# A mixer's MLP products in fp32r with high and low parts, bias rows as additions, expert weights loaded later

## The edit

The two MLP products take three fp32r passes each (high x high, high x low, low x high). W1 and W2 are split once ahead of the first sweep. ScalarE evicts y and every gelu twice (whole and high part), VectorE subtracts for the low part. The bias rows bo and b2 are spread over the partitions once, by a product, and added by VectorE. The first residual addition now has the bias with it. The expert weights are loaded after the mixer instead of in its second sweep. Tiles are moved to make room.

```diff
+        with ExitStack() as early:
+            w1_h, w2_h = lb("w1_h", [P, KF, HID], F32R), lb("w2_h", [P, HM, D], F32R)
+            g_l = lb("g_l", [P, HM, CW], F32R)
+            b_whole = lb("b_whole", [P, 2, CW])
+            y_l = [lb(f"y_l{b}", [P, KF, CW], F32R) for b in (0, 1)]
+        with nc.sbuf_tensor("ew_s", [P, EW, D], F32) as ew_s:
+            pass
+        ew_l = sb("ew_l", [P, EW, D], F32R)
...
@@ scalar
             act.wait_ge(params, 16 * N_PARAMS)
+            act.wait_ge(zeroed, 16 * 5)
+            for to, of in ((w1_h, w1_s), (w2_h, w2_s)):
+                copy(to[:, :, :], of[:, :, :]).then_inc(mix_w_high, 1)
...
+            def mlp_split(n, w, half, high, of, func, **k):
+
+                if not (isinstance(n, int) and n < 2):
+                    act.wait_ge(mlp_low, n - 1)
+                nc.scalar.activation(b_whole[:, half, 0:w], of, func, **k)
+                return nc.scalar.activation(high, of, func, **k).then_inc(mlp_high, 1)
+
             def y_evac(i, b):
                 act.wait_ge(y_T, i + 1)
                 for f in range(KF):
-                    ins = nc.scalar.activation(yT[b][:, f, :], ps[:, 2 + f, :], ACT.Identity,
-                                               scale=lnp[:, 2, f:f + 1], bias=lnp[:, 3, f:f + 1])
-                ins.then_inc(yT_ready, 1)
+                    mlp_split(i * B_SPLITS + f, CW, f, y_h[b][:, f, :], ps[:, 2 + f, :], ACT.Identity,
+                              scale=lnp[:, 2, f:f + 1], bias=lnp[:, 3, f:f + 1])
 
             def gelus(i, w, m0, m1):
                 for m in range(m0, m1):
                     act.wait_ge(hid_ps, i * HM + m + 1)
-                    nc.scalar.activation(gT[:, m, 0:w], ps[:, 4 + m % 4, 0:w], ACT.Gelu,
-                                         bias=b1_s[:, m:m + 1]).then_inc(hid_ready, 1)
+                    mlp_split(i * B_SPLITS + KF + m, w, m % 2, g_h[:, m, 0:w], ps[:, 4 + m % 4, 0:w], ACT.Gelu,
+                              bias=b1_s[:, m:m + 1])
+                    act.wait_ge(mlp_high, i * B_SPLITS + KF + m + 1)
+                    act.sem_inc(hid_ready, 1)
...
             with act.Fori(LOAD_FROM // 2, FULL // 2 - 1) as it:
                 for b in (0, 1):
-                    load_experts(it * 2 + b - LOAD_FROM)
                     b_step(it * 2 + b, b, it)
...
             act.dma_start(cx[:, :, :], x_rows(xm_rows, 0)).then_inc(cx_in, 16)
+            for part in range(LOADS):
+                load_experts(part)
             act.wait_ge(ew_loaded, 16 * LOADS)
@@ tensor
+            for k, row_ in enumerate((bo_row, b2_row)):
+                ins = mm(ps[:, 4 + k, 0:D], ones[0:1, :], row_[0:1, :], start=True, stop=True)
+            ins.then_inc(row_ps, 1)
+            pe.wait_ge(row_read, 1)
             norm_ahead(pe, a_first, a_step)
             pe.wait_ge(kv_masked, 1)
+            pe.wait_ge(mix_w_low, 2)
...
                     for f in range(KF):
-                        mm(tile(0, j), qT[:, f, j * P:(j + 1) * P], kvw[:, f, :], start=f == 0, stop=False)
-                    ins = mm(tile(0, j), ones[0:1, :], bo_row[0:1, :], start=False, stop=True)
+                        ins = mm(tile(0, j), qT[:, f, j * P:(j + 1) * P], kvw[:, f, :], start=f == 0, stop=f == KF - 1)
...
                     for k in range(KF):
-                        ins = mm(ps[:, 4 + m % 4, 0:w], w1_s[:, k, m * P:(m + 1) * P], yT[b][:, k, 0:w], start=k == 0, stop=k == KF - 1)
+                        wh, wl = w1_h[:, k, c], w1_l[:, k, c]
+                        mm(o, wh, y_h[b][:, k, 0:w], start=k == 0, stop=False)
+                        mm(o, wh, y_l[b][:, k, 0:w], start=False, stop=False)
+                        ins = mm(o, wl, y_h[b][:, k, 0:w], start=False, stop=k == KF - 1)
                     ins.then_inc(hid_ps, 1)
 
             def down(i, b, j0, j1, nt):
                 if j0 == 0:
+                    pe.wait_ge(mlp_low, (i + 1) * B_SPLITS)
                     pe.wait_ge(hid_ready, (i + 1) * HM + 1)
                 for j in range(j0, j1):
+                    o, c = tile(6, j), slice(j * P, (j + 1) * P)
                     for m in range(HM):
-                        mm(tile(6, j), gT[:, m, j * P:(j + 1) * P], w2_s[:, m, :], start=m == 0, stop=False)
-                    ins = mm(tile(6, j), ones[0:1, :], b2_row[0:1, :], start=False, stop=True)
+                        wh, wl = w2_h[:, m, :], w2_l[:, m, :]
+                        mm(o, g_h[:, m, c], wh, start=m == 0, stop=False)
+                        mm(o, g_h[:, m, c], wl, start=False, stop=False)
+                        ins = mm(o, g_l[:, m, c], wh, start=False, stop=m == HM - 1)
...
             def b_step(i, b, it):
-                pe.wait_ge(yT_ready, i + 2)
+                pe.wait_ge(mlp_low, i * B_SPLITS + KF)
                 hidden(i, b, CW, 0, 2)
@@ vector
+            v.wait_ge(row_ps, 1)
+            V.tensor_copy(bo_b[:, :], ps[:, 4, 0:D])
+            V.tensor_copy(b2_b[:, :], ps[:, 5, 0:D]).then_inc(row_read, 1)
+            for n_, (w_, h_, l_) in enumerate(((w1_s, w1_h, w1_l), (w2_s, w2_h, w2_l))):
+                v.wait_ge(mix_w_high, n_ + 1)
+                V.tensor_tensor(l_[:, :, :], w_[:, :, :], h_[:, :, :].bitcast(F32), ALU.subtract).then_inc(mix_w_low, 1)
             norm_ahead(v, a_first, a_step)
...
+            def mlp_lows(i, w, m0, m1):
+                for m in range(m0, m1):
+                    v.wait_ge(mlp_high, i * B_SPLITS + KF + m + 1)
+                    V.tensor_tensor(g_l[:, m, 0:w], b_whole[:, m % 2, 0:w], g_h[:, m, 0:w].bitcast(F32), ALU.subtract).then_inc(mlp_low, 1)
+
+            def y_lows(i, b):
+                for f in range(KF):
+                    v.wait_ge(mlp_high, i * B_SPLITS + f + 1)
+                    V.tensor_tensor(y_l[b][:, f, :], b_whole[:, f, :], y_h[b][:, f, :].bitcast(F32), ALU.subtract).then_inc(mlp_low, 1)
+
-            def q_softmax(i, b):
+            def q_softmax(i, b, lows):
...
                 V.tensor_tensor(e, q, qmax[:, :].unsqueeze(2).to_broadcast([P, groups, HD]), ALU.subtract).then_inc(q_shift, 1)
+                lows()
                 v.wait_ge(q_exp, i + 1)
...
             def attended(i, b):
+                v.wait_ge(bn_in[b], (i + 2 - b) * 8)
+                link(V.tensor_tensor(xb_n[b][:, :, :], xb_n[b][:, :, :], bo_b[:, :].unsqueeze(1).to_broadcast([P, CT, D]), ALU.add))
                 v.wait_ge(at_ps, i + 1)
-                v.wait_ge(bn_in[b], (i + 2 - b) * 8)
                 link(V.tensor_tensor(h[b][:, :, :], rows(0), xb_n[b][:, :, :], ALU.add))
...
                 link(V.tensor_tensor(xo, xo, h[b][:, 0:nt, :], ALU.add))
+                link(V.tensor_tensor(xo, xo, b2_b[:, :].unsqueeze(1).to_broadcast([P, nt, D]), ALU.add))
                 v.wait_ge(mlp_ps, i + 1)
                 V.tensor_tensor(xo, xo, rows(6, nt), ALU.add).then_inc(xo_ready, 1)
 
-            def b_next(i, b):
-                q_softmax(i, b)
+            def b_next(i, b, lows):
+                q_softmax(i, b, lambda: lows(0, HM // 2))
+                lows(HM // 2, HM)
                 attended(i, b)
                 y_norm(i, b)
+                y_lows(i, b)
```

More of the change, by code:

```diff
@@ L38 @@
 SPLITS = 2 * EXP + 1
+B_SPLITS = KF + HM
 BN_EPS = 1e-3
@@ L133, in build @@
             swaps = [eb(f"swaps{b}", [P, LIST // 2], U8) for b in (0, 1)]
-            units = eb("units", [P, UNITS, 2, UNIT])
             zeros = eb("zeros", [P, KF * CW])
@@ L148, in build, with lb @@
             place_i, part_f, row_f = eb("place_i", [P, UNITS], I32), eb("part_f", [P, UNITS]), eb("row_f", [P, UNITS])
-            adr, row_i = eb("adr", [P, UNITS], I32), eb("row_i", [P, UNITS], I32)
-        ew_l = sb("ew_l", [P, EW, D])
+            row_i = eb("row_i", [P, UNITS], I32)
+            units, adr = eb("units", [P, UNITS, 2, UNIT]), eb("adr", [P, UNITS], I32)
+        with ExitStack() as early:
+            def lb(name, shape, dt=F32):
+                return early.enter_context(nc.sbuf_tensor(name, shape, dt))
+            w1_h, w2_h = lb("w1_h", [P, KF, HID], F32R), lb("w2_h", [P, HM, D], F32R)
[5 more added lines that the diff above has]
+        ew_l = sb("ew_l", [P, EW, D], F32R)
         ring = sb("ring", [P, RING, D])
@@ L160, in build @@
             wx_s, wo_s = mb("wx_s", [P, KF, D]), mb("wo_s", [P, KF, D])
-            w1_s, w2_s = mb("w1_s", [P, KF, HID]), mb("w2_s", [P, HM, D])
+            with nc.sbuf_tensor("w1_s", [P, KF, HID], F32) as w1_s, nc.sbuf_tensor("w2_s", [P, HM, D], F32) as w2_s:
+                pass
+            w1_l, w2_l = mb("w1_l", [P, KF, HID], F32R), mb("w2_l", [P, HM, D], F32R)
             bdq = mb("bdq", [P, P])
@@ L177, in build @@
             h = [mb(f"h_mix{b}", [P, CT, D]) for b in (0, 1)]
-            yT = [mb(f"yT{b}", [P, KF, CW]) for b in (0, 1)]
-            gT = mb("gT", [P, HM, CW])
+            y_h = [mb(f"y_h{b}", [P, KF, CW], F32R) for b in (0, 1)]
+            bo_b, b2_b = mb("bo_b", [P, D]), mb("b2_b", [P, D])
```

(43 more changed lines are left out.)

## The computation

```
xn = layernorm(x)
gnn = segment_sum(edge_weight * xn[src], dst)          # 100000 edges
h = linear_no_attn(layernorm(xn)*w + b) + xn           # the mixer's attention, ends in "@ Wo.T + bo"
y = gelu((layernorm(h)*w2 + b2_) @ W1.T + b1)          # W1 is 1024 x 256
mix = y @ W2.T + b2 + h                                # W2 is 256 x 1024
x = x + gnn + mix
out = x + experts(layernorm(x))                        # 8 experts, 3 products of 256 x 256 each, softmax shares
```

## The kernel as it stood

| what | value |
|---|---|
| median of three runs | 2669.81 us |
| profiled execution, its span | 2671.39 us, 2669.6 us |
| PE, DVE, ACT, POOL busy, share of the span | 81%, 51%, 39%, 51% |
| granted clock of TensorE, mean | 0.953 |
| second sweep, one chunk (L807 of one chunk to the next: 738.66 to 779.90) | 41.24 us |
| in it, first hidden product to first gelu (723.04 to 728.78) | 5.74 us |
| in it, a gelu of 128x512 (L583) | 0.69 us |
| in it, the exponential of the softmax (L561), and a table load of ScalarE | 1.06 us, 1.28 us |
| in it, a VectorE addition of 128x1024 (L1259, L1261) | 1.22 us |
| expert phase: an eviction to fp32r (L660), a subtraction to a low part (L1354) | 763 ns, 672 ns |
| an expert weight load (L625, 6 of 1.05 MB), issue to landing, median | 6.2 us |
| split of the expert weights: high parts (L649), after the mixer | 983.70 to 996.28 us |

### Its profile

The page is one execution under the profiler, slowest core; times in us unless marked ns, Lnnn a source line. Parts: engine busy times, 40 slices in busy tenths (PEclk is TensorE's granted clock), DMA queues, the critical chain, the costliest instruction groups (busy, mean ns, idle before and its releaser), DMA issues.

```text
span 2669.6 us, 36569 instructions
## 1 busy us (share of the span) xinstructions
PE 2170.8 (81%) x10173; PEld 1630.7 (61%) x10174; DVE 1369.6 (51%) x3272; ACT 1042.4 (39%) x1622; POOL 1369.9 (51%) x1340
## 2 busy tenths in 40 slices
PE   0002886999999985799889989899899989898998
PEld 0001554566666654577777767777777767776787
DVE  9997773222333224445454545454555545554555
ACT  5433562323334240333343333333334333343456
POOL 4994777700002017565656565656565656565620
PEclk9999997999999997799999999999999999999999
DMA  3001331212214113333333333333333333333340
GB/s 100 0 0 41 121 112 61 59 50 79 89 52 126 43 45 104 87 82 93 84 92 83 94 87 89 87 95 87 90 90 95 85 86 87 91 89 88 89 54 10
DMA packets 137224, 206.71 MB, mean 77 GB/s; under 512 B 47004, under 2 KB 100624, under 8 KB 136976
## 3 DMA queue, kind: packets, MB, share of 16 engines
q0 software_dynamic: 55072, 131.06, 18.3%
q10 hardware_dynamic: 57228, 66.83, 7.7%
q1 hardware_dynamic: 24804, 7.30, 1.2%
HBM read 175.57 MB, written 29.00 MB: 77 GB/s over the span
## 4 chain that ended last, share of the span: by engine, by line
PE 68%; DVE 12%; DMA 7%; issue 5%; ACT 5%; POOL 2%; DVEq 1%; ACTq 0%; SPq 0%; POOLq 0%
PE ps L884 16%; PE ps L913 7%; PE ps L840 7%; PE ps L832 6%; PE ps L914 6%; PE ps L915 6%; DMA ring<-xn_rows,gather_idx 6%; PE ps L939 3%; PE ps L940 3%; PE ps L941 3%; PE ps L814 2%; DVE wts L1125 2%; DVE wts L1126 2%; POOL ring L355 2%; PE ps L815 1%
## 5 line engine op out<-in xcount | busy, mean ns | idle before, releaser
L355 POOL DMA_INDIRECT ring<-xn_rows,gather_idx x992 | 977.0, 985 | 1055.4 <-PE ps L884 460.9
L884 PE MATMUL ps<-ring,select 128*128 x1976 | 535.8, 428 | 160.6 <-SPq L414 144.6
L659 ACT ACTIVATE whole<-ps,bn_t,bn_s 128x512 f32<-128x512 f32 (+1 forms) x416 | 320.3, 770 | 746.5 <-PE ps L915 477.3
L884 PEld LDWEIGHTS ps<-ring,select 128*128 128x128 f32 x1976 | 388.5, 209 | 285.3 <-issue 221.9
L1354 DVE TENSOR_TENSOR h_l<-whole,h_h 128x512 fp32r<-128x512 f32 (+1 forms) x416 | 275.8, 672 | 259.2 <-ACT h_h L660 257.8
L1311 DVE TENSOR_SCALAR select<-iota,row_of,recs 128x128 f32<-128x128 f32 x988 | 296.1, 350 | 219.0 <-PE ps L884 187.0
L660 ACT ACTIVATE h_h<-ps,bn_t,bn_s 128x512 fp32r<-128x512 f32 (+1 forms) x416 | 317.6, 763 | 0.0
L338 POOL DMA_INDIRECT edge_table<-units,adr x233 | 226.6, 972 | 103.2 <-issue 77.3
L939 PE MATMUL ps<-ew_h,h_h 128*128 128x256 f32 x784 | 221.5, 283 | 4.7 <-DVE x L1347 4.7
L940 PE MATMUL ps<-ew_l,h_h 128*128 128x256 f32 x784 | 219.1, 279 | 0.0
L941 PE MATMUL ps<-ew_h,h_l 128*128 128x256 f32 x784 | 218.6, 279 | 0.0
(11 more groups left out here) (217 smaller groups left out, 3067.8 us busy)
## 6 DMA issues: line engine op xcount, KB each, us to landing
ring<-xn_rows,gather_idx POOLq DMA_INDIRECT x992, 2.8
xa<-in_x ACTq DMA_DIRECT2D x26, 512.0 KB, 3.6
xn_rows<-xa_n ACTq DMA_DIRECT2D x13, 512.0 KB, 3.0
xmid<-xmT ACTq DMA_DIRECT2D x13, 512.0 KB, 2.7
xmT<-xmid ACTq DMA_DIRECT2D x13, 512.0 KB, 6.1
xa_n<-xn_rows ACTq DMA_DIRECT2D x13, 512.0 KB, 5.8
cx<-xm_rows ACTq DMA_DIRECT2D x13, 512.0 KB, 4.8
xm_rows<-xa ACTq DMA_DIRECT2D x12, 512.0 KB, 3.4
```

The costliest lines, as they stand in the source:

```text
L355: pool.indirect_dma_start(ring[:, j, :], None, xn_rows, bass.IndirectOffsetOnAxis(ap=gather_idx[:, half, j % HALF:j % HALF + 1], axis=0),) ...
L659: nc.scalar.activation(whole[:, half, 0:w], src_, func, **k)
L884: mm(ps[:, 6, 0:D], select[:, t, :], ring[:, bass.ds((q % (RING // GT)) * GT + t, 1), :], start=False, stop=False).then_inc(tiles_used, 1)
```

## Timing with the edit

Run time went up by 1.4%.

The changed kernel took 2710.43 us (median of four runs, 2700.04 to 2715.39) against 2670.84 us before (2669.16 to 2680.06): a ratio of 1.0136, 95% interval 1.0098 to 1.0174. It is slower by 1.4%. (The time before is here the median of four runs.) The span of the profiled execution grew from 2669.6 to 2707.1 us.

A forecast was written before the change was run, and what follows sets the result against it. The prediction took TensorE to bound the second sweep before, and a chain through ScalarE and VectorE after. Twelve chunks (28 us), the weight split (9) and the late load (18) were added, giving 2725 us, between 2672 and 2772.

The forecast's parts named there:

- TensorE bounds the sweep before and would need only 30 us a chunk after: Mixer's second sweep: TensorE busy 41.20 of 41.2 us a chunk before; 30.3 us needed after, though the sweep would not follow.
- this saving: Second sweep's products: three fp32r passes take 0.35 or 0.70 us against 0.456 or 0.858 for f32, saving 5.9 us a chunk.
- Bias rows: 0.62 us each, 5.0 a chunk: Second sweep: eight bias rows at 0.62 us each leave TensorE, saving 5.0 us a chunk.
- The evictions stand in the chain: Second sweep: ten more evictions of about 0.7 us delay the down projection; a chunk takes about 41.4 us before clock loss.
- Pauses lower the clock, 2 to 3 us a chunk: Second sweep: TensorE idles twice for some 4 us; a few products at clock 0.50 add 2 to 3 us.
- Twelve chunks add 28 us: Second sweep: a chunk takes about 43.5 us instead of 41.2, so twelve chunks add 28 us.
- Splitting the weights ahead of the first sweep: 9 us: Before the mixer's first sweep: splitting the weights there adds about 9 us.
- The late load of the expert weights: 18 us: After the mixer: loading 6.3 MB, six loads of 6.2 us each, holds up the first blocks by about 18 us.

## Afterwards

### Why the prediction was right, and where it was off

The main cause of the slower kernel: the split of the activations puts ten second evictions of ScalarE, some 0.6 us each, into the chain that every chunk of the second sweep must go through. TensorE waits for that chain, and what it saves in products and bias rows is spent in pauses. With one eviction instead of two, and all other instructions left, the kernel took 2641.49 us instead of 2710.43 (1.3% less than the kernel before instead of 1.4% more), and a chunk 37.30 us instead of 42.66.

- *TensorE bounds the sweep before and would need only 30 us a chunk after.* The first half held: with the bias rows alone turned into additions TensorE stayed full, and the chunk fell from 41.30 to 34.78 us. After the whole change TensorE was busy for 33.6 of 42.6 us, part of it at the lower clock. The fp32r passes did cost what those of the experts cost, 0.12 us at 256 columns and 0.23 at 512. The Trainium skill's page "FP8 and Floating Point Precision", section "TensorE Precision Notes", says that true FP32 takes four passes through the array. The trace comes near that: an f32 product of 512 columns took 0.858 us and one fp32r pass 0.233, a ratio of 3.7. Three passes of 0.233 us take a fifth less than 0.858, and that is all that pays for the split. The forecast put this saving at 5.9 us a chunk, with 0.456 us for an f32 product of 256 columns; without a bias row beside it such a product took 0.431, which leaves some 5.1.
- *Bias rows: 0.62 us each, 5.0 a chunk.* Too small. Alone they gave 6.5 us a chunk, 0.82 each: a product of one partition also held up the products beside it, eight of which took 3.65 us with it and 3.45 without. The additions that replace them cost VectorE 1.22 us each; with TensorE full they were off the path, while in the changed kernel the addition of b2 stands in the chain, ahead of the first gelu. This part of the change alone made the kernel 3.2% faster (2591.1 us); the rest, which is the split of activations and weights and the late load, took that and 40 us more.
- *The evictions stand in the chain; first gelu 7.2 us after the first hidden product, last low part at 23.5, the next chunk at 41.4 without the clock.* Right within 0.7 us: in the trace the first gelu came 7.1 us after the first hidden product, the last low part was done after 23.8 us, and with the pauses filled so that the clock stayed up a chunk took 40.7 us. With one eviction instead of two a chunk took 37.3 us, and without VectorE's subtractions, both evictions left, still 41.2. So the evictions are the larger part, the subtractions the smaller one.
- *Pauses lower the clock, 2 to 3 us a chunk.* The granted clock of the sweep was 0.87 against 1.00 in a chunk before, and behind two pauses of 4.2 and 3.1 us the first down products came every 0.21 us instead of 0.12, at a granted clock of 0.50, which is the level of 1.2 GHz. The Trainium skill's page "TensorE: Matmul & The Clock Gate", section "What's actually happening", knows the same two levels, 1.2 GHz when cold and 2.4 GHz when warm. Products that nobody uses, put into the pauses, gave back 1.9 us a chunk in the sweep, a little under the forecast. The kernel as a whole got only 4 us faster by this filling (2706.18 us), less than its runs differ, because the expert phase took 18 us longer in the execution with a trace; why is open.
- *Twelve chunks add 28 us.* They added 16.4: a chunk took 42.66 us instead of the 43.5 of the forecast. Most of that difference lies behind the last low part, where the attention took 3.3 us and not 4.25: the forecast had its products without bias rows too dear, since it took off only 0.62 us for each row. The clock makes up another 0.2 us. This is the term that was most off in the sum.
- *Splitting the weights ahead of the first sweep: 9 us.* Measured 8.9, from two copies on ScalarE, 3.69 us together, and two subtractions on VectorE, 4.49 us together, and two short copies of the bias rows, that now stand ahead of the first normalization.
- *The late load of the expert weights: 18 us.* Too large: 8.2 in the trace. Moved alone the load cost 8.4 us in the same stretch of its trace, and some 6 by the times. The six loads overlapped, so that they were through in 29 us instead of six times 6.2 us, and the first block sums ran meanwhile.
- *Left out of the sum:* the stretch up to the first chunk of the second sweep, whose attention nothing overlaps, gained 6.7 us, and the last chunk, from its transposes to the first block sum, lost 8.5 us. The gain is from the bias rows at the lower clock: with these alone turned into additions the same stretch gained 7.5 us, and the first attention took 5.8 us instead of 12.7. The two nearly cancel.

The forecast of 2725 us held, 15 us above the measured time, because the chain was followed through one chunk step by step; the busy times alone would have said 30 us a chunk, and so a sweep some 130 us shorter. The miss is two terms that were too large, by 12 us for the twelve chunks and 10 for the late load; what the sum left out gave back 4 us.

Not shown: what the fp32r products would be worth with the chain shortened in another way. Even with one eviction the kernel was 50 us slower than with f32 products and added biases, 2641.49 against 2591.1 us. Some 30 of these lie in the twelve chunks (37.30 against 34.78 us each), most of the rest in the split of the weights and the late load.

### What to carry to other kernels

Before trading TensorE time for evictions, follow one period through all engines in order: here some 5 us less of products a chunk, bias rows aside, cost ten evictions and ten subtractions in the chain, and the chain won. A change of several parts is worth taking apart: the bias additions alone were worth 3.2%, hidden behind a loss of more than that. Three fp32r passes against one f32 product saved only about a fifth of TensorE's time, so what makes the parts must add less than that to whatever sets the pace.

### What the runs showed of the hardware

- A bias row as a product of one partition cost 0.82 us of TensorE for 256 columns of f32, almost twice the 0.43 us that a down product with all 128 partitions cost (3.45 us for eight).
- A table load took 1.28 us each time, and around the softmax's exponential of 1.06 us there are two in every chunk. The Trainium skill's page "ScalarE: Activation LUTs", section "What ACT_TABLE_LOAD costs", gives about 1283 ns for the load, and the trace agrees. The drain of about 1380 ns that the same section adds for every switch does not show here: the exponential ended at 751.65 us, the load began at 751.66 and the next gelu at 752.96.
- The expert phase, with the same instructions, took from 1580.6 to 1591.9 us in the executions of six kernels (1582.8 in the changed one) and 1600.9 us in the one with filled pauses. So a saving of 20 us ahead of it need not arrive at the end.
